# A convolution stage with two loaded relative sections instead of four, an early first piece of the second value slot, and stores in finer parts

## The diff under test

Each chunk now loads two relative sections, each 706 elements long instead of 596; the other two sections (partitions 64 to 127) are ScalarE copies of the first 64 partitions at an offset of 108 elements. ScalarE makes the copies for the chunk four ahead, in the middle of its own chunk (ahead of the copy of bank 2), and VectorE's table waits for the copies. The second value slot gets its buffer from the start, and its first piece (22 images, one half) is cleared and loaded during the values, from ScalarE's queue. The last two tiles of the values are activated and stored by halves, the first 128 channels with a semaphore of their own, and the last piece of slot 0 waits for those stores alone. A chunk of y is stored in four parts instead of two. Some small tensors of the MLP move into the place of that value slot.

```diff
@@
 CHUNKS = D // CC
 YC = CC // 2
 Y_PARTS = 4
+Y_STORES = 4
 FIRST_Y = 2
 AR = 4
-A_SECTIONS = 4
+A_SECTIONS = 2
 VC = P
 V_PIECES = 6
 FIRST_PIECES = (0, 20, 40, 58, IMAGES)
@@
 VP = ROWS_HALF * PAD
 HALF_SIDE = SIDE // 2
 WINDOW = (TROWS + 1) * REL + 2
+SECTION = WINDOW + 2 * REL * (4 - A_SECTIONS) + 2
+SECTION -= SECTION % 2
+A_COPIES = 4 // A_SECTIONS - 1
 GT = 4
 GROUPS = -(-TILES // GT)
 SHORT = GROUPS * GT - TILES
...
@@
         wu_stage = env.xt.rearrange("p i c -> p (i c)").rearrange("p (k n) -> p k n", n=D)
         wu_staged, wu_hi, wu_lo = sem("wu_staged"), sem("wu_hi_done"), sem("wu_lo_done")
         v_stored = [sem(f"vA_stored{i}") for i in range(2)]
+        v0_stored, last_act = ([sem(f"{n}{i}") for i in range(2)] for n in ("vA_first_stored", "vA_last_act"))
         turned, hi_ready, lo_ready = sem("turnedA"), sem("hiA"), sem("loA")
         v_prod, v_pre, v_act = sem("v_prod"), sem("v_pre"), sem("v_act")
         xt_ready, xt_stored = sem("xtA_ready"), [sem(f"xtA_stored{i}") for i in range(2)]
         block = ctx.enter_context(nc.Block())
         PAIRS = TILES // 2
-        v_cleared = sem("v_cleared")
+        v_cleared, v1_cleared = sem("v_cleared"), sem("v1_first_cleared")
+        V1_AFTER = -(-MORE_PIECES[1] * POS // (2 * P))
         CLEARS = 8
         STORES = 4
         LAST_PIECE = len(FIRST_PIECES) - 2
@@
 
             def last_v():
                 for s in range(2):
-                    sp.wait_ge(v_stored[s], 16 * STORES * PAIRS)
+                    sp.wait_ge(v_stored[s], 16 * STORES * (PAIRS - 1))
+                    sp.wait_ge(v0_stored[s], 16 * STORES)
                 load_v(sp, env, 0, 0, 0, *FIRST_PIECES[LAST_PIECE:])
 
             b = d["L0_conv_bv"]
@@
                 nc.gpsimd.memset(env.shared[0:VP, (j - 1) * n:j * n], 0.0).then_inc(v_cleared, 1)
                 for s in range(2):
                     root(j, s, False)
+            nc.gpsimd.memset(env.v[1][0:VP, 0, 0:MORE_PIECES[1], :], 0.0).then_inc(v1_cleared, 1)
             done = CLEARS + 1
             for i in range(WU_PARTS):
 
@@
             for s in range(2):
                 bias(PAIRS - 1, s, False)
             for n in range(2):
-                dve.wait_ge(env.A_loaded[n], A_SECTIONS * 16)
+                dve.wait_ge(env.A_copied, n + 1)
                 make_table(nc, env, n, n).then_inc(env.T_ready, 1)
 
         @block.tensor
@@
                     act.wait_ge(v_stored[s], 16 * STORES * pairs_of(piece))
                 load_v(act, env, 0, 0, kh, *FIRST_PIECES[piece:piece + 2])
 
+            def first_v1():
+                act.wait_ge(v1_cleared, 1)
+                for s in range(2):
+                    act.wait_ge(v_stored[s], 16 * STORES * V1_AFTER)
+                load_v(act, env, 0, 1, 0, *MORE_PIECES[0:2])
+
             FIRST_AT = {2 * before_pair(piece) + kh: (piece, kh) for piece in range(LAST_PIECE) for kh in range(2)}
             for t in range(TILES):
                 high(t // 2, t % 2, t < 2)
@@
                     store_v(t - 2)
                 if t in FIRST_AT:
                     first_v(*FIRST_AT[t])
+                if t == 2 * V1_AFTER + 12:
+                    first_v1()
+                if t >= TILES - AR:
+                    n = t - (TILES - AR)
+                    act.wait_ge(env.A_loaded[n], 16 * A_SECTIONS)
+                    copy_sections(nc, env, n).then_inc(env.A_copied, 1)
+            def last_tile(t):
+                s = t % 2
+                for n in range(2):
+                    c = slice(n * D // 2, (n + 1) * D // 2)
+                    act.wait_ge(v_pre, 2 * t + n + 1)
+                    nc.scalar.activation(v[s][:, c], v[s][:, c], ACT.Silu).then_inc(last_act[s], 1)
+                    act.wait_ge(last_act[s], n + 1)
+                    for a, b, image, pos in rows_of(t):
+                        rows = env.v_dram[:, pos:pos + 2 * (b - a) - 1:2, image, :]
+                        if n == 0:
+                            act.dma_start(rows[0], v[s][a:b, 0:VC]).then_inc(v0_stored[s], 16)
+                        else:
+                            act.dma_start(rows[1:].rearrange("k q c -> q k c"), v[s][a:b, VC:].rearrange("p (k c) -> p k c", c=VC)).then_inc(v_stored[s], 16)
+
             for t in range(TILES - 2, TILES):
-                silu(t)
-                store_v(t)
+                last_tile(t)
+            for s in range(2):
+                act.wait_ge(v0_stored[s], 16 * STORES)
+            load_v(act, env, 0, 0, 1, *FIRST_PIECES[LAST_PIECE:])
             for s in range(2):
                 act.wait_ge(v_stored[s], 16 * STORES * PAIRS)
-            load_v(act, env, 0, 0, 1, *FIRST_PIECES[LAST_PIECE:])
 
 
 def tiles(g):
@@
     rows = env.a_dram.rearrange("(n c) k f -> n (c k) f", c=CC)
     for b in range(A_SECTIONS):
         at = 2 * b * REL
-        src = rows[bass.ds(n, 1), :, at:at + WINDOW].rearrange("o r f -> (o r) f")
-        sp.dma_start(env.A[par][b * 2 * CC:(b + 1) * 2 * CC, :], src).then_inc(env.A_loaded[par], 16)
+        span = min(SECTION, A_ROW - at)
+        src = rows[bass.ds(n, 1), :, at:at + span].rearrange("o r f -> (o r) f")
+        sp.dma_start(env.A[par][b * 2 * CC:(b + 1) * 2 * CC, 0:span], src).then_inc(env.A_loaded[par], 16)
+
+
+def copy_sections(nc, env, slot):
+
+    rows, shift = A_SECTIONS * 2 * CC, A_SECTIONS * 2 * REL
+    for i in range(1, A_COPIES + 1):
+        copy = nc.scalar.copy(env.A[slot][i * rows:(i + 1) * rows, 0:WINDOW], env.A[slot][0:rows, i * shift:i * shift + WINDOW])
+    return copy
 
 
 def make_table(nc, env, slot, par):
 
     turned = env.T[par].rearrange("q c (r j k) -> q r j c k", r=TROWS, k=2)
     for jj in range(HALF_SIDE):
-        windows = bass.AP(env.xt_place, slot * WINDOW + 2 * jj, [[env.xt_place.shape[1], P], [REL, TROWS], [REL, 2], [1, PAD]])
+        windows = bass.AP(env.xt_place, slot * SECTION + 2 * jj, [[env.xt_place.shape[1], P], [REL, TROWS], [REL, 2], [1, PAD]])
         tr = nc.vector.transpose(turned[:, :, jj], windows)
     return tr
 
@@
     PIECE_LOADS = ROWS_HALF * 16
     FIRST_LOADS = 2 * (len(FIRST_PIECES) - 1)
     SPLIT_AT = 3
+    COPY_AHEAD = AR
     PIECES = [(kh, b0, b1) for b0, b1 in zip(MORE_PIECES[:-1], MORE_PIECES[1:]) for kh in range(2)]
     with ExitStack() as ctx:
         sb = lambda n, s, t=F32: ctx.enter_context(nc.sbuf_tensor(n, s, t))
         sem = lambda n: ctx.enter_context(nc.semaphore(n))
-        v1 = sb("vB1", [P, 2, IMAGES, VC])
-        env.v.append(v1)
+        v1 = env.v[1]
+        place = sb("vB1_place", [P, 2 * IMAGES * VC])
         v, T, v_loaded, A_loaded, T_ready = env.v, env.T, env.v_loaded, env.A_loaded, env.T_ready
         y = [sb(f"yB{i}", [P, HQ, POS]) for i in range(2)]
         ps = [ctx.enter_context(nc.psum_tensor(f"psB{i}", [P, 512], F32)) for i in range(2 * BANKS)]
@@
 
         @block.gpsimd
         def _(pool):
-            for kh, b0, b1 in PIECES:
+            for kh, b0, b1 in PIECES[1:]:
                 nc.gpsimd.memset(v1[0:VP, kh, b0:b1, :], 0.0).then_inc(v1_cleared, 1)
             for i, (hi, lo) in enumerate(w_halves):
                 pool.wait_ge(w_hi, i + 1)
@@
                 if not (last and s == 1 and tt >= TPV - AR):
                     sp.wait_ge(T_ready, n + 1)
                     load_A(sp, env, n + AR, tt % AR)
-                if tt < V_PIECES and not (s == 1 and last):
+                if tt < V_PIECES and not (s == 1 and last) and not (first and s == 0 and tt == 0):
                     if first and s == 0:
-                        sp.wait_ge(v1_cleared, tt + 1)
+                        sp.wait_ge(v1_cleared, tt)
                     elif tt == 0:
                         sp.wait_ge(bank_ready, BANKS * n)
                     if s == 0:
@@
                 sp.dma_start(t[:], d[name]).then_inc(env.b_loaded, 16)
             sp.wait_ge(T_ready, CHUNKS)
             for par in range(2):
-                for half in range(2):
-                    sp.wait_ge(y_stored[par][half], 16 * FIRST_Y * CHUNKS // (2 * DC))
+                for part in range(Y_STORES):
+                    sp.wait_ge(y_stored[par][part], 16 * FIRST_Y * CHUNKS // (2 * DC))
             load_xt(sp, env, 0, tiles(0))
             for m in range(FIRST_Y):
                 load_y(sp, env, env.first_y[:, m, :], env.first_y_loaded[m], 0, m, tiles(0))
@@
                 n = 2 * TPV * j + TPV * s + tt
                 if first and n < 2:
                     return
-                dve.wait_ge(A_loaded[tt % AR], BLOCKS * 16 * (2 * TPV // AR * j + TPV // AR * s + tt // AR + 1))
+                dve.wait_ge(env.A_copied, n + 1)
                 dve.wait_ge(bank_ready, BANKS * (n - 1))
                 make_table(nc, env, tt % AR, tt % 2).then_inc(T_ready, 1)
 
@@
 
         @block.scalar
         def _(act):
-            def store_y(n, par, half):
-                dst = env.y_dram.rearrange("(n h) b q p -> n (h b) q p", h=2)[bass.ds(n, 1), :, half * HQ // 2:(half + 1) * HQ // 2, :]
```

(67 more changed lines are left out.)

## The computation

```python
u = silu(ln(x) @ Wu + bu)                   # [64, 14, 14, 1024]
v = silu(ln(x) @ Wv + bv)
a = mlp(relative positions 27 x 27)         # [27, 27, 1024], times gamma ** distance
y[b, i, j, c] = sum over i', j' of a[i - i', j - j', c] * v[b, i', j', c]
x = x + (u * y) @ Wo + bo
x = x + haar_ffn(ln(x))                     # fc1 512 -> 2048, gelu, fc2 -> 256
```

## Where the time went without the edit

| | |
|---|---|
| time, median of 3 runs | 2873.6 us (2873.6 to 2878.93) |
| profiled execution, its own time | 2887.25 us |
| span in its trace | 2885.5 us |
| TensorE busy | 2775.6 us (96%) |
| VectorE busy | 1955.7 us (68%) |
| ScalarE busy | 988.1 us (34%) |
| GpSimd busy | 372.5 us (13%) |
| values stage, last matmul starts | 758.3 us |
| convolution, first matmul to first matmul of the groups | 773.7 to 1188.4 us |
| HBM read, written | 221.20 MB, 162.53 MB |

### Its profile

How to read it: one execution, slowest core, us unless ns; L and a number is a source line. 1 busy time by engine, 2 the same in 40 slices (tenths; PEclk the granted TensorE clock), 3 DMA queues, 4 the chain that set the end, 5 groups by cost and what they waited for, 6 DMA issues and landing times.

```text
span 2885.5 us, 50273 instructions
## 1 busy us (share of the span) xinstructions
PE 2775.6 (96%) x17002; PEld 2396.8 (83%) x17002; DVE 1955.7 (68%) x3834; ACT 988.1 (34%) x1880; POOL 372.5 (13%) x318
## 2 busy tenths in 40 slices
PE   8999999999789988899999999999999999999998
PEld 7777877877678888788888888888888888888887
DVE  6565556555578887666777777666666667667775
ACT  4333333333223222433333333333333333333334
POOL 4021001011200000211111111111111111111110
PEclk9999999999899999999999999999999999999999
DMA  3466676776799999622222223222222222322220
GB/s 138 167 160 171 172 213 167 183 188 180 168 294 319 285 313 324 185 87 77 75 74 73 73 74 91 79 76 73 73 73 73 73 73 85 92 82 76 73 59 30
DMA packets 327700, 385.24 MB, mean 134 GB/s; under 512 B 89342, under 2 KB 239614, under 8 KB 322120
## 3 DMA queue, kind: packets, MB, share of 16 engines
q1 hardware_dynamic: 202936, 274.95, 31.5%
q10 hardware_dynamic: 124656, 108.91, 14.3%
HBM read 221.20 MB, written 162.53 MB: 133 GB/s over the span
## 4 chain that ended last, share of the span: by engine, by line
PE 55%; DVE 1%; issue 1%; SPq 0%; DMA 0%; POOL 0%; ACT 0%; DVEq 0%; POOLq 0%
PE work L1118 28%; PE acc L1118 18%; PE ffn L1118 10%; SPq L735 0%; PE ffn L1143 0%; DVE zh L1355 0%; DVE u L1352 0%; DVE zl L1357 0%; DMA y<-y_scratch 0%; DVE s L1297 0%; DVE r L1293 0%; DVE r L1321 0%; DVE w_lo L1303 0%; DVE xtl L1280 0%; ACT u L1235 0%
## 5 line engine op out<-in xcount | busy, mean ns | idle before, releaser
L1235 ACT ACTIVATE u<-work,bu 128x512 f32<-128x512 f32 (+1 forms) x200 | 136.0, 680 | 786.7 <-PE work L1118 786.7
L765 DVE STREAM_TRANSPOSE T<-xt 128x672 f32<-128x672 f32 x448 | 344.6, 841 | 73.6 <-PE psB L891 65.7
L1400 DVE TENSOR_TENSOR hl<-hf,hh 128x256 fp32r<-128x256 f32 (+1 forms) x400 | 168.5, 422 | 307.8 <-ACT hh L1255 307.0
L617 PE MATMUL psVA<-wv_hi,xthA 128*128 128x512 f32 x784 | 320.5, 409 | 2.2 <-DVE xtlA L564 2.2
L1118 PE MATMUL work<-xth,wu_hi 128*128 128x512 f32 (+1 forms) x800 | 315.6, 395 | 5.2 <-DVE xtl L1280 5.2
L1118 PE MATMUL acc<-wo_hi,zh 128*128 128x512 f32 x784 | 310.0, 395 | 5.7 <-DVE zl L1357 5.7
L1118 PE MATMUL work<-xth,wu_lo 128*128 128x512 f32 (+1 forms) x800 | 313.9, 392 | 0.0
L1118 PE MATMUL work<-xtl,wu_hi 128*128 128x512 f32 (+1 forms) x800 | 313.6, 392 | 0.0
L617 PE MATMUL psVA<-wv_lo,xthA 128*128 128x512 f32 x784 | 312.8, 399 | 0.0
L617 PE MATMUL psVA<-wv_hi,xtlA 128*128 128x512 f32 x784 | 312.1, 398 | 0.0
L1118 PE MATMUL acc<-wo_lo,zh 128*128 128x512 f32 x784 | 309.2, 394 | 0.0
(11 more groups left out here) (133 smaller groups left out, 5553.6 us busy)
## 6 DMA issues: line engine op xcount, KB each, us to landing
y_scratch<-yB ACTq DMA_DIRECT2D x128, 392.0 KB, 8.8
xA<-in_x SPq DMA_DIRECT2D x98, 256.0 KB, 3.3
xt_scratch<-xtA SPq DMA_DIRECT2D x98, 256.0 KB, 3.4
xt<-xt_scratch SPq DMA_DIRECT2D x24, 1024.0 KB, 7.6
x<-in_x SPq DMA_DIRECT2D x24, 1024.0 KB, 5.0
out<-r SPq DMA_DIRECT2D x23, 1024.0 KB, 5.2
y<-y_scratch SPq DMA_DIRECT2D x232, 98.0 KB, 2.6
xt<-rel_kernel SPq DMA_DIRECT2D x256, 74.5 KB, 8.1
```

Source lines behind the costliest of these rows:

```text
L617: mm = nc.tensor.matmul(psV[s][n][:], a[:, k * P:(k + 1) * P], b[:, k, n * 512:(n + 1) * 512], start=(k == 0 and i == 0), stop=(k == EC - ...
L765: tr = nc.vector.transpose(turned[:, :, jj], windows)
L1235: nc.scalar.activation(u[:, m % 2, 0:n], work[m % 2][:, 0:n], ACT.Silu, bias=bu[:, m:m + 1]).then_inc(u_ready, 1)
L1400: nc.vector.tensor_tensor(hl[:, m % HR, 0:pairs], hf[:, m % 2, 0:pairs], hh[:, m % HR, 0:pairs].bitcast(F32), ALU.subtract).then_inc(hl_re ...
```

## Expected

The DMA engines were taken to bound the convolution, busy 0.93 of it. Saved bytes 31 us less 14 us for finer stores leave 17; with perhaps 3 from the seam, 19 us was taken in all: 2854.6 us, range 2834 to 2877.

## On the chip

The kernel now needs 2.9% more time.

The changed kernel takes 2960.23 us (median of 4 runs, 2952.63 to 2969.45) against 2874.98 us before; the ratio is 1.0287, 95% interval 1.0261 to 1.0312. Its profiled execution has a span of 2967.7 us, 82.2 us more than the profile before.

What follows compares the result with a forecast made beforehand.

Steps and rivals of the forecast that it cites:

- Bytes taken out of this stage come back as time: In the convolution, 9.1 MB less to load at 291 GB/s saves 31 us, with at most 43 us to gain.
- The 43 us of idle time: In the convolution, TensorE is busy 367.0 of 410.2 us; the 43 us less is the most that saved bytes return.
- The price of the finer stores: Convolution's y stores, twice as many and half as long: 16384 more packets cost 14 us if a tenth is per packet.
- The seam, 3 us less: The seam of 15 us before the convolution loses perhaps 3 us by the early stores.
- The waits at the slot borders go: In the convolution, TensorE's idle time sits at value slot borders, waits of 9.0 and 7.9 us; fewer bytes recover it.
- fewer slow matmuls: After convolution waits, TensorE's first 128 records take 13.9 or 12.9 us instead of 10.9; these get fewer.
- The strongest way to slower: ScalarE waits mid-chunk for sections, delaying PSUM copies and y stores; stage 10 us longer, 2884 us; chance of slower 0.16.

## Afterwards

### Why the prediction was wrong

The main cause of the slowdown is that the rows of the y stores were halved, from 3136 to 1568 bytes. With the stores put back to two parts and all else kept, the kernel took 2874.5 us instead of 2960.2. With four parts as the only change to the old kernel it took 2928.1 us against 2877.9. With two store points kept, but each half sent as two transfers of 1568-byte rows, it took 2953.0 us.

Two queues share the DMA engines in the convolution: SyncE's, with the relative sections and the next slot's values, and ScalarE's, with the y stores (the y queue). While the values load, the y queue gets about one packet, which is one row, for each packet of the other queue. It got 49 packets per us before and 50 after, which is 138 GB/s before and 70 after. The y buffers come free late: ScalarE waited 153.6 us for its stores instead of 100.4, PSUM was emptied late, and TensorE waited 68.9 us for ScalarE instead of 1.7.

The Trainium skill, "DMA: Bandwidth & Descriptors", section "Queues, rings and completion order", says that each DMA engine "round-robins between the queue rows it has work for, at *packet* granularity". The trace's counts fit that, with 1603 packets of SyncE's queue to 1627 of y before and 1329 to 1693 after, in 33 and 34 us; that a packet of the profile is one turn is not shown by a run here.

Point by point:

- **"Bytes taken out of this stage come back as time": wrong here.** Two loaded sections and the early piece took out 9 MB, priced at 31 us. With these kept and y in two stores the kernel was 3.3 us below before (ratio 0.9989, interval 0.9971 to 1.0008). TensorE's waits for values at the slot borders did nearly go. But ScalarE still waited 102.4 us for y stores (100.4 before) and now 65.9 us for sections, and TensorE 20.8 us for ScalarE. The traces of these two kernels, with a convolution of 389.4 us against 410.2, look better than the medians, as the traced execution of the old kernel was a slow one (2887.25 us) and that with two stores the fastest of ten. The 43 us of idle time that the prediction started from were read from that slow execution. A busy share of 0.93 and 291 GB/s told that the engines were full, not that every queue gains when one is relieved. Cutting the section loads into more packets beside two stores gave 2880.9 us, no gain, so how the rest was lost stays open.
- **The price of the finer stores, 14 us of engine time from "a tenth per packet": the step that failed.** The loss measured 86 us within the change and 50 us alone. The packets of the y queue took 179.8 us of the 16 engines (36.8% of 488.7 us) instead of 151.4 us (36.9% of 410.2 us), 28 us more, and with four parts as the only change 169.7 us (37.7% of 450.0 us), 18 us more. So the term was too small even as a price per packet, and most of the loss lies outside it. Two queues that compete were treated as one pool of time. Left out were that half a row moves half the bytes for the y queue's packet, and that the other queue's packets take longer beside it: nearly the same packets of SyncE's queue took 192 ns each with y in two parts and 241 ns in four. Cutting the section loads, which added some 5900 packets to SyncE's queue, made the changed kernel 25 us faster (2935.1 us), which a price per packet alone cannot give.
- **The seam, 3 us less: wrong.** TensorE stood 15.0 us ahead of its first convolution matmul before and 15.5 us after; with two stores, which leaves that code as changed, 14.8 us. The stores by halves did not shorten it.
- **The waits at the slot borders go: right, but in the changed kernel this proves little.** The second slot started without the 9.0 us wait of before. With four stores alone, sections and values loaded as in the old kernel, it did so too: a TensorE that is held up elsewhere leaves the values more time. The evidence for this step is the kernel with two stores, where hardly more than the seam's wait for values was left. The prediction also hoped for fewer slow matmuls, which that kernel had: 361.5 us busy at a granted clock of 0.98, instead of 367.0 us at 0.94. With four stores the opposite came. Many waits of 1 to 3 us, in place of a few of 2 to 9 us, went with a mean granted clock of 0.86, and of the 78 us of growth 47 are matmul time and 31 idle time. Not all of the 47 us is clock: 16 records by themselves take 1.60 us at the full clock too, and in a stream 1.37 us (10.92 us for 128), so about 11 us (an estimate: 48 stops of 0.23 us) come from the stops themselves. The Trainium skill, "TensorE: Matmul & The Clock Gate", section "A second HAM failure mode: psum-queue depth-cycling", tells of a kernel in which frequent short idles of TensorE between groups of matmuls make its clock swing between two levels. The trace agrees: 16 records took 1.61 us at a granted clock of 1.00 and, 10 us later, 2.89 us at 0.50.
- **The strongest way to slower, ScalarE held by the section loads, at 2884 us: right that ScalarE's order would carry the loss, wrong in what holds it.** It waited 35.0 us for sections and 153.6 us for its y stores. With two stores it waited longer for sections, 65.9 us, and the kernel was no slower than before.

Two other explanations were tried. That ScalarE waits and issues at four points per chunk is not the cause, since the run with two store points and halved rows lost nearly as much (2953.0 us); the cost of twice as many issues, 0.34 us of ScalarE each, was not tested by itself. With cuts of 1536 and 1600 bytes, so that rows start at multiples of 64 bytes, the kernel took 2966.1 us, so where the rows start isn't the cause either.

What stays open: why the sum of both queues falls, from 309 to 231 GB/s in the two stretches of 33 and 34 us in which values load, with the engines busy in both. A packet of SyncE's queue took 164 ns for 3.5 KB before (49.8% of 33 us on 16 engines over 1603) and 261 ns for 4.1 KB after; in proportion, an estimate, its larger size makes 29 of these 97 ns. The turns tell who gets the engines, not this loss.

### What to carry to other kernels

Before a store is cut finer along its rows, look at what else is in the DMA engines at that time: here another queue brought packets of 10 KB, a store with half the row moved half the bytes per packet, and the engines behind its buffer waited. Read the competing stretch by packets per queue, not by the bytes or the busy share of the stage. And price short waits in the middle of a matmul stream by the matmul time as well as by the idle time: here the first grew by 47 us, the second by 31 us. Before a gain is read from two traces, compare the time of each traced execution with the median of its kernel: here two traces differ by 21 us in a stage where the medians differ by 3.3 us in all.

### What the runs showed of the hardware that was not expected

- Two DMA queues with work pending got packets at 1.0 to 1.3 of the one for one of the other, with 3136-byte and with 1568-byte rows in the one, and rows of 10,752 bytes in the other: 1627 to 1603 before, 1788 to 1653 with four stores alone, 1693 to 1329 in the changed kernel, 2048 to 1815 with the section loads cut.
- Adding packets without bytes to one queue sped up the kernel, from 2960.2 to 2935.1 us, when the other queue's small packets were what it waited for.
- Packets of SyncE's queue, nearly the same in number and bytes, took 192 ns each beside y rows of 3136 bytes and 241 ns beside rows of 1568 bytes.
- Sixteen matmul records of the convolution took 1.60 us at a granted clock of 1.00 or, after short waits, up to 2.89 us at 0.50.
